# The first norm made in turned layout on VectorE, from a turned copy of x and norms spread through memory

## What was changed

The host also passes x turned, features on partitions. For pairs 2 to 15 the statistics are taken from a copy of x loaded earlier (`xn`), the factor and the shift (448 words for a pair) are written to memory as one row and read back onto all 128 partitions (`norms`), and VectorE makes h1T from the turned x by a product and a sum over 128 x 448. TensorE's transposes and ScalarE's norm and copy of these pairs are gone; pairs 0 and 1 are made as before. The order of the steps moves on TensorE, ScalarE, VectorE and GpSimd: the statistics are now made for pair s + 4, h1T for pair s + 3, GpSimd's biased sum waits for that h1T, the rotation on VectorE stands before the first residual, the first query product before the first y, and the cross transposes between the two halves of the output product. Around the last steps some early tiles are loaded later and some tile work is reordered. The core of the diff:

```diff
@@ -114,6 +115,10 @@
         xs = sb("xs", [T, 2, G, DX])
         h1 = sb("h1", [T, G, D])
         h1T = sb("h1T", [P, HALF, G, T])
+        xn = sb("xn", [T, 2, G, D])
+        xT = sb("xT", [P, 2, HALF, GT])
+        rsnm = sb("rsnm", [T, 2, 2, G])
+        norms = sb("norms", [P, 2, 2, GT])
         tq = sb("tq", [P, 2, HALF, GT])
         tk = sb("tk", [P, 2, HALF, GT])
         qr = sb("qr", [P, HALF, G, T])
@@ -161,9 +166,10 @@
 
         ve = [sb(f"ve{n}", [T, G]) for n in range(3)]
         nmean = [sb(f"nmean{n}", [T, G]) for n in range(3)]
-        rs = {(n, k): sb(f"rs{n}{k}", [T, G]) for n in range(2) for k in range(2)}
-        nm = {(n, k): sb(f"nm{n}{k}", [T, G]) for n in range(2) for k in range(2)}
+        rs = {(1, k): sb(f"rs1{k}", [T, G]) for k in range(2)}
+        nm = {(1, k): sb(f"nm1{k}", [T, G]) for k in range(2)}
         for k in range(2):
+            rs[0, k], nm[0, k] = rsnm[:, k, 0], rsnm[:, k, 1]
             rs[2, k], nm[2, k] = row[:, k, :, C_RSTD], row[:, k, :, C_SHIFT]
 
         frac = sb("frac", [TP, 2, E])
@@ -258,6 +269,13 @@
 
 
 
+
+        def h1T_made(eng, p):
+
+            if isinstance(p, int) and p < 2:
+                eng.wait_ge(a_h1T, p + 1)
+            else:
+                eng.wait_ge(d_h1T, p - 1)
 
         def live(p):
             return not isinstance(p, int) or 0 <= p < NP
@@ -298,6 +316,27 @@
                 sp.dma_start(xs[:, slot, :, E:], x_rows[bass.ds(p * GT, GT), :].rearrange("(g t) d -> t g d", g=G)
                              ).then_inc(l_x[slot], 16)
 
+            def load_stats_x(p, slot):
+                if not isinstance(p, int) or p >= 4:
+                    wait(sp, d_st[0], p - 1)
+                sp.dma_start(xn[:, slot], x_rows[bass.ds(p * GT, GT), :].rearrange("(g t) d -> t g d", g=G)
+                             ).then_inc(l_xn[slot], 16)
+
+            def load_turned_x(p, slot):
+                wait(sp, d_h1T, p - 3)
+                sp.dma_start(xT[:, slot].rearrange("p c n -> p (c n)"), x_turned[bass.ds(p * P, P), :]
+                             ).then_inc(l_xT[slot], 16)
+
+            def spread_norms(p, slot, half):
+
+                sp.wait_ge(g_rs[0], p + 1)
+                with nc.allow_non_contiguous_dma(reason="448 words, to be read back as one row"):
+                    sp.dma_start(row_norms[slot:slot + 1, :].rearrange("o (v g t) -> t (o v) g", v=2, g=G), rsnm[:, slot]
+                                 ).then_inc(s_norms[slot], 16)
+                sp.wait_ge(s_norms[slot], half * 16)
+                sp.dma_start(norms[:, slot].rearrange("p v n -> p (v n)"), row_norms[slot:slot + 1, :].to_broadcast([P, 2 * GT])
+                             ).then_inc(l_norms[slot], 16)
+
             def load_ctx(p, slot):
                 wait(sp, pe_z, (p - 1) * HALF)
                 sp.dma_start(cx[:, slot].rearrange("p g c -> p (g c)"), ctxs[bass.ds(p * P, P), :]
@@ -311,8 +350,13 @@
                                  ).then_inc(l_rows[j % HELD], 16)
 
             def step(s, k, half):
-                if live(s + 1):
-                    load_ctx(s + 1, 1 - k)
+                load_ctx(s + 1, 1 - k)
+                if live(s + 4):
+                    load_stats_x(s + 4, k)
+                if live(s + 3):
+                    spread_norms(s + 3, 1 - k, half + 1 + k)
+                if live(s + 4):
+                    load_turned_x(s + 4, k)
                 if live(s + 3):
                     load_x(s + 3, 1 - k)
                 if isinstance(s, int) and s == 0:
@@ -322,8 +366,7 @@
                     sp.wait_ge(d_row, 1)
                     for n in range(2):
                         sp.wait_ge(s_scat[n], 16 + 16 * G * (EARLY + 1) // 2)
-                    load_rows(0, EARLY_TILES // 2)
-                    load_rows(EARLY_TILES // 2, EARLY_TILES // 2)
+                    load_rows(0, RING)
 
             load_x(0, 0)
             sp.dma_start(cst[:, 0:K_COS], consts[:, 0:K_COS]).then_inc(l_ident, 16)
@@ -331,13 +374,20 @@
             load_x(1, 1)
             sp.dma_start(cst[:, K_COS:], consts[:, K_COS:]).then_inc(l_cst, 16)
             sp.dma_start(wfold[:, :, :, :].rearrange("p a c m -> p (a c m)"), w_fold).then_inc(l_fold, 16)
+            load_stats_x(2, 0)
             sp.dma_start(wout[:, :, :].rearrange("p c m -> p (c m)"), w_out).then_inc(l_out, 16)
             sp.dma_start(bfold[:, :], b_fold).then_inc(l_bfold, 16)
             sp.dma_start(bout[:, :], b_out.to_broadcast([T, DX])).then_inc(l_bout, 16)
+            load_turned_x(2, 0)
+            load_stats_x(3, 1)
             load_ctx(0, 0)
+            spread_norms(2, 0, 1)
+            load_turned_x(3, 1)
             load_x(2, 0)
             steps(sp, step)
             load_ctx(LAST, LAST % 2)
+            sp.wait_ge(pe_xs, LAST * G + 1)
+            load_rows(RING, EARLY_TILES - RING)
 
 
             sp.wait_ge(d_row, 2)
@@ -362,7 +412,7 @@
             def first_product(p, n):
 
                 ps, ready, used = ((ps_q, pe_q, d_tq), (ps_k, pe_k, d_tk))[n]
-                wait(pe, a_h1T, p + 1)
+                h1T_made(pe, p)
                 wait(pe, used, p)
                 for c in range(HALF):
                     m = pe.matmul(ps[:, c], wself[:, n, c], h1T[:, c].rearrange("p g t -> p (g t)"), start=True, stop=True)
@@ -567,20 +617,16 @@
                 cross_scores(s, k, half, 0)
                 cross_scores(s, k, half, 1)
                 first_probs_T(s + 1)
-                if live(s + 2):
-                    first_transposes(s + 2)
                 cross_probs_T(s, 0)
+                first_product(s + 2, 0)
                 first_y(s + 1)
-                if live(s + 2):
-                    first_product(s + 2, 0)
                 cross_probs_T(s, 1)
-                if live(s + 2):
-                    first_product(s + 2, 1)
+                first_product(s + 2, 1)
                 cross_z(s, k)
-                if live(s + 2):
-                    first_v(s + 2)
+                first_v(s + 2)
+                cross_out(s, (0,))
                 cross_transposes(s + 1)
-                cross_out(s)
+                cross_out(s, (1,))
 
             def step_before_last(s, k, half):
                 cross_queries(s)
@@ -611,8 +657,8 @@
                 tile_T(1)
                 cross_probs_T(s, 0)
                 tile_T(2)
+                cross_probs_T(s, 1)
                 tile(1)
-                cross_probs_T(s, 1)
                 ranks(s - 1)
                 cross_z_of(s, k, 0)
                 cross_z_of(s, k, 1)
@@ -654,8 +700,10 @@
 
             tile_T(3)
             tile_T(4)
+            tile(3)
             pe.wait_ge(d_x2, NP)
-            for j in range(3, EARLY_TILES):
+            tile_T(5)
+            for j in range(4, EARLY_TILES):
                 if j + 2 < EARLY_TILES:
                     tile_T(j + 2)
                 tile(j)
@@ -854,7 +897,7 @@
                 tile(j)
                 if j + 3 < EARLY_TILES:
                     tile_norm(j + 3)
-                if j == 5:
+                if j == 7:
                     routing(LAST)
             tile_norm(EARLY_TILES)
             tile_norm(EARLY_TILES + 1)
@@ -880,8 +923,23 @@
                 a.then_inc(d_mv[n], 1)
 
             def first_norm(p, slot, n):
-                dve.wait_ge(l_x[slot], n)
-                norm_sums(p, 0, lambda g: xs[:, slot, g, E:])
+
+                if isinstance(p, int) and p < 2:
+                    dve.wait_ge(l_x[slot], n)
+                    norm_sums(p, 0, lambda g: xs[:, slot, g, E:])
+                else:
+                    dve.wait_ge(l_xn[slot], n)
+                    norm_sums(p, 0, lambda g: xn[:, slot, g])
+
+            def normed_turned(p, slot, half):
+                dve.wait_ge(l_norms[slot], half * 16)
+                dve.wait_ge(l_xT[slot], half * 16)
+                dve.tensor_tensor(xT[:, slot], xT[:, slot],
+                                  norms[:, slot, 0:1].to_broadcast([P, HALF, GT]), ALU.mult).then_inc(d_scaledT, 1)
+                dve.wait_ge(d_scaledT, p - 1)
+                wait(dve, pe_v, p)
+                dve.tensor_tensor(h1T.rearrange("p c g t -> p c (g t)"), xT[:, slot],
+                                  norms[:, slot, 1:2].to_broadcast([P, HALF, GT]), ALU.add).then_inc(d_h1T, 1)
 
             def centred_router():
 
@@ -1141,24 +1199,24 @@
                 cross_min(s, 1)
                 if live(s - 1):
                     route_key(s - 1)
-                if ends_early:
-                    early_tiles()
+                rotate(s + 2, 0)
                 first_residual(s + 1, 1 - k)
                 cross_sum(s)
                 cross_norm(s + 1, 1 - k)
                 norm_means(s + 1, 1)
+                rotate(s + 2, 1)
+                rotated_keys(s + 2)
+                if live(s + 3):
+                    normed_turned(s + 3, 1 - k, half + 1 + k)
+                if live(s - 1):
+                    route_scale(s - 1, 1 - k)
```

(78 more changed lines are left out.)

## The computation

```python
x = x + self_attention(layernorm(x))     # 16 interleaved value groups, rope, causal, scores over all 256 columns
x = x + cross_attention(layernorm(x), ctx)
x = x + top1_of_8_experts(layernorm(x))

def _layernorm(x, axis=-1, eps=1e-05):
    m = jnp.mean(x, axis=axis, keepdims=True)
    v = jnp.var(x, axis=axis, keepdims=True)
    return (x - m) / jnp.sqrt(v + eps)
```

## The kernel as it stood

| | |
|---|---|
| time, median of 3 runs | 316.86 us (316.5 to 316.88) |
| profiled execution | 316.68 us, span 314.9 us |
| TensorE busy | 291.7 us (93%) |
| TensorE weight loads busy | 252.8 us (80%) |
| VectorE busy | 228.9 us (73%) |
| ScalarE busy | 180.8 us (57%) |
| GpSimd busy | 184.3 us (59%) |
| share of TensorE in the chain that ended last | 76% |
| x, transfers of one pair | 224 KB, x16 |
| context, transfers of one pair | 1518 KB, x16 |

### One profiled run, no edit

How to read it: one execution, slowest core, us unless ns; L and a number is a source line. 1 busy time by engine, 2 the same in 40 slices (tenths; PEclk the granted TensorE clock), 3 DMA queues, 4 the chain that set the end, 5 groups by cost and what they waited for, 6 DMA issues and landing times.

```text
span 314.9 us, 7204 instructions
## 1 busy us (share of the span) xinstructions
PE 291.7 (93%) x1850; PEld 252.8 (80%) x1850; DVE 228.9 (73%) x850; ACT 180.8 (57%) x577; POOL 184.3 (59%) x351
## 2 busy tenths in 40 slices
PE   8998999999999999999999999999999997899900
PEld 8886989898989888897989898988887786678800
DVE  2473778797878888888878887888886765857730
ACT  2537566657466666666665757556656565378600
POOL 2522345565747575665756564757566564777772
PEclk9999999999999999999999999999999998899975
DMA  7854494353516252534344262615169020388220
GB/s 253 311 187 172 161 426 115 164 152 126 198 64 224 59 197 59 197 76 180 102 165 142 118 198 75 225 61 198 33 163 299 24 93 34 119 259 262 100 84 13
DMA packets 16279, 47.96 MB, mean 152 GB/s; under 512 B 2711, under 2 KB 11015, under 8 KB 13952
## 3 DMA queue, kind: packets, MB, share of 16 engines
q1 hardware_dynamic: 12464, 38.19, 36.0%
q0 software_dynamic: 3504, 8.96, 8.2%
q10 hardware_dynamic: 288, 0.54, 0.5%
HBM read 38.73 MB, written 9.38 MB: 153 GB/s over the span
## 4 chain that ended last, share of the span: by engine, by line
PE 76%; DMA 6%; issue 5%; DVE 5%; POOL 4%; ACT 2%; POOLq 1%; DVEq 0%; ACTq 0%
PE bank L453 12%; PE bank L436 11%; PE bank L471 8%; PE bank L368 7%; PE bank L424 7%; PE bank L380 5%; PE bank L390 4%; PE bank L404 4%; DMA out<-eo,eid 4%; POOL out L1333 3%; PE bank L443 3%; PE bank L359 2%; DMA routed_rows<-rowx,pos 2%; PE bank L624 2%; PE bank L413 2%
## 5 line engine op out<-in xcount | busy, mean ns | idle before, releaser
L1285 POOL TENSOR_SCALAR ve<-mv 112x2 f32<-112x2 f32 x48 | 10.8, 225 | 74.7 <-DVE mv L879 74.7
L1318 POOL DMA_INDIRECT routed_rows<-rowx,pos x32 | 32.0, 999 | 21.8 <-issue 18.7
L436 PE MATMUL bank<-cx,qt 128*112 128x375 f32 x128 | 43.0, 479 | 0.0
L1333 POOL DMA_INDIRECT out<-eo,eid x35 | 35.0, 1000 | 11.1 <-issue 6.8
L453 PEld LDWEIGHTS bank<-xpT,cx 128*128 128x128 f32 x336 | 39.7, 192 | 0.0
L453 PE MATMUL bank<-xpT,cx 128*128 128x112 f32 x336 | 39.6, 274 | 0.0
L549 PE MATMUL bank<-wexp,ehT 128*128 x140 | 37.3, 394 | 1.9 <-ACT ehT L726 1.9
L436 PEld LDWEIGHTS bank<-cx,qt 128*112 128x112 f32 x128 | 21.3, 176 | 13.4
L471 PE MATMUL bank<-wvo,zT 128*112 128x264 f32 x128 | 31.3, 386 | 0.0
L368 PE MATMUL bank<-h1T,wself 128*128 128x224 f32 x128 | 29.4, 355 | 0.3 <-ACT h1T L690 0.3
L772 ACT ACTIVATE qt<-bank,bqk 128x224 f32<-128x224 f32 x32 | 14.3, 447 | 26.2 <-PE bank L424 26.2
(11 more groups left out here) (146 smaller groups left out, 697.6 us busy)
## 6 DMA issues: line engine op xcount, KB each, us to landing
cx<-in_ctxs SPq DMA_DIRECT2D x16, 1518.0 KB, 6.3
er_rows<-routed_rows SPq DMA_DIRECT2D x35, 130.0 KB, 2.8
xs<-in_x SPq DMA_DIRECT2D x16, 224.0 KB, 2.7
wexp<-in_w_expert SPq DMA_DIRECT2D x1, 2048.0 KB, 8.5
routed_rows<-padt POOLq DMA_DIRECT2D x2, 520.0 KB, 5.3
bexp<-in_b_expert SPq DMA_DIRECT2D x1, 1024.0 KB, 10.5
wfold<-in_w_fold SPq DMA_DIRECT2D x1, 768.0 KB, 6.2
out<-eo,eid POOLq DMA_INDIRECT x35, 2.4
```

Source lines behind the costliest of these rows:

```text
L436: m = pe.matmul(ps_xs[g], qt[:, c, g], cx[:, slot, g, NAT + c * S:NAT + (c + 1) * S], start=(c == 1), stop=(c == 0))
L1318: pool.indirect_dma_start(out=scratch, out_offset=bass.IndirectOffsetOnAxis(ap=pos[:, slot, g:g + 1].bitcast(U32), axis=0), in_=row[:, slo ...
L1333: pool.indirect_dma_start(out=out_rows, out_offset=bass.IndirectOffsetOnAxis(ap=eid[:, k:k + 1], axis=0), in_=eo[:, k], in_offset=None, bo ...
```

## A guess before measuring

TensorE was taken to set the pace of the pipelined middle: 316.9 - 7.8 (transposes) + 1.3 (stalls) + 0.7 (prologue) - 1.0 (drain) = 310.1 us. Predicted 310 us, 305.5 to 315 in 8 of 10 cases.

## On the chip

The edit cost 19.4% of the run time.

The kernel after takes 378.79 us (median of 4 runs, 375.66 to 379.22) against 316.68 us before: ratio 1.194, 95% interval 1.188 to 1.199. The forecast was 310 us. Two of the changed kernels further down (379.7 and 371.5 us) had one slow execution each, 386.7 and 375.4 us, which their medians include and their ratios leave out.

What follows compares the result with a forecast made beforehand.

Steps and rivals of the forecast that it cites:

- The norms' trip through memory has most of a round to land: In the loop: the norms' write and read back would have most of a round to land; no time put in the sum.
- the four transposes of each pair: TensorE, first norm of 14 pairs: removing them gives 14 x 0.56 = 7.8 us if TensorE stays the limit.
- the sign: Whole kernel: faster 0.83, the same 0.05, slower 0.12.
- the 0.48 us: TensorE, one pair's four transposes of the first norm: 0.48 us in the chain, against 0.64 us as a timeline burst.
- The small stalls: In the loop before the cross scores, with little spare VectorE time: about 0.1 us a round, 1.3 us in all.
- The two passes: VectorE's added 128x448 passes out of SBUF: estimated 1.3 us uncontended, up to 3 contended.
- the rival: Loop: passes contended at 3 us, VectorE limits at 15.0 us a round, about 322 us; slower had 0.12.
- VectorE's time as such: In the loop: VectorE's work would come to 13.3 us of a round of 14.1, leaving little spare.
- The last stretch: The drain: its order, with VectorE and GpSimd waiting in turns, may give 1 us.
- The start: The prologue: more transfers and a first pass over pairs 2 and 3 on VectorE, 0.7 us lost.

## Review

### Why the prediction was wrong

The main cause of the slowdown is the norms' trip through memory, and in it the write of 448 single words for each pair. With the write left out and the norms buffer filled by a load that waits for nothing, the kernel takes 320.6 us in place of 378.8; with the trip kept and the same words written as 112 pieces of 16 bytes it takes 327.1 us. Writing the words as single pieces costs 51.7 us of the 62.1. The packet records show how: the last of the 448 words has been moved 1.5 us after the write's issue, and the landing comes 6.0 us later (medians); with 112 pieces it comes 0.6 us later.

**"The norms' trip through memory has most of a round to land" failed, and made 58 of the 62 us.** The forecast put nothing for the trip into its sum, and no duration stood behind it. In one round of the trace the trip took 9.1 us from the write's issue to the read's and 4.5 us for the read; with the powers ahead of it that is 15.2 us, against a round of 14.6 us. It also did not have a round to itself: the statistics of the next pair stand behind this pair's turned norm on VectorE, and its powers behind the biased sum on GpSimd, which waits for that norm. So the trip lay in a loop with itself, and the round went from 14.62 to 18.99 us. Reading the order of two engines in the diff would have shown the loop. The loop alone is not the cost: it is just as closed with the 112 pieces, and the kernel takes 327.1 us, because there the trip is short. The length of a write of 448 single words could not be read from a row of before, and should have widened the range upwards by several us a round.

**The loop was not the only one.** With the statistics and the powers moved ahead of h1T, so that the loop is open by order, the kernel still took 379.2 us: the write, issued 6 us earlier in its round, was waited for 197.2/14 = 14.1 us a pair in place of 8.0, because its words now left behind the context load's packets (7.8 us after issue in place of 1.5) and the landing still came 6.1 us after the last of them. SyncE issues the next context load and the next write behind that wait; that this second loop is what held the round is read from the trace and not tested alone. With the context load on a queue of its own and the old order the kernel took 379.7 us, the write 7.7 us; with both edits, 371.5 us and 12.2 us. Order and queues moved the first part of the write's time about; only other pieces removed the second.

**That the four transposes of each pair come back, 7.8 us in all "if TensorE stays the limit", failed too, and this took the sign: with the trip gone the kernel is still 4 us slower than before and not faster.** In the kernel before with three of the four transposes cut and nothing else changed, the time was 317.3 us, ratio 1.0027 (1.0010 to 1.0045), at an unchanged 14.62 us a round. The instruction behind them needs ScalarE's exponentials, which in one round of the trace ended 0.05 us before it started; TensorE's 100% busy share hid that the transposes were filler. The chain of waits that I read the 0.48 us from follows an engine's own last instruction when nothing is seen to wait, and so shows filler as if it were the limit.

**The small stalls, put at about 0.1 us a round, were too small.** Without the trip the round is 15.01 us. Against a round of before less the transposes' 0.48 us (14.14 us) that is 0.87 us of stall. Two of TensorE's waits add up to about that: 5.1 us in 11 rounds for the exponentials, whose hole is no longer filled, and 4.9 us in 11 rounds for VectorE's first residual, which the new order puts behind 1.2 us of rotation. That such a hole opens is shown by the run with three transposes cut (0.29 us in its timeline). The second is read from the waits, and that the new order causes it is not shown: I did not run the old order of rotation and products with the new norm.

**What held.** The two passes took 0.62 us each, 1.25 us together, for an estimate of 1.3 us. Even with GpSimd's sum let loose beside them they took 0.64 and 0.69 us on average, far from the 3 us of the rival. VectorE's sum of keys, beside which GpSimd's sum ran before, fell from 1.49 to 0.69 us for its two halves once that sum was held back. VectorE's time as such was not short: with one pass left out as well as the trip, the kernel took 319.2 us for 320.6, 1.4 us less where 0.62 us a round would have been about 8.7. The last stretch gained 1.4 us, for 1.0 forecast. The start lost 6.8 us for 0.7 forecast, and nothing of it is left without the trip (pair 0 starts its value product at 35.12 us, before at 35.33): that too was the trip. The rival named in the prediction, contended passes that make VectorE the limit, did not occur; the slowdown came from a term that had been passed over.

### What to carry to other kernels

Before a transfer is put between two engines, find what its source waits for and what waits for its result, through the program order of every engine and of the queue that issues it; if the two meet, the whole trip is paid in each round, however much idle time it seems to have. Look at the pieces of a store to memory and not only at its bytes, and give it a price by them: lay the words of a partition side by side, even if the read has to sort them. And before time is taken off an engine that is busy all the time, look at the instruction behind the piece to be removed: if what it needs ends just before it starts, the piece may be filler. Leave it out alone and measure: here that gave nothing.

### What the runs showed of the hardware

- Two stores of the same 1.8 KB, in 448 pieces of 4 bytes and in 112 of 16, landed 7.8 and 2.5 us after issue (medians). In the trace's packet records a piece of 4 bytes occupies its engine for 8.9 ns on average, which for 448 pieces on 16 engines is 448 x 8.9 / 16 = 0.25 us. In one round of the trace the write is issued at 155.48 us, its last word's packet ends 1.46 us later, no packet of any transfer is recorded in the next 3.8 us, and the landing comes 9.08 us after issue. Over 14 writes the wait behind the last packet is 6.0 us (median), 5.5 to 6.1 us in the runs with another order or queue, and 0.6 us with 112 pieces. So the engines' work on the packets is a small part; what the landing waits for in that time no run here shows.
- The Trainium skill, "DMA: Bandwidth & Descriptors", section "Specifications", says that below 512 B a transfer is done as read-modify-write. Both stores are below that, so the rule by itself does not tell them apart; that each small piece costs a read beside its write would fit the 5.3 us between them, but is not shown. The section "Anatomy of one DMA — SWDGE (gpsimd) path" of the same page of the Trainium skill puts the fixed cost at about 2.0 us, mostly the wait for the memory's receipt. It speaks of transfers that GpSimd issues; the two stores are issued by SyncE. The store in 112 pieces, 2.5 us, is near that figure; the one in 448 is not.
- The slow store slowed what ran beside or behind it. The median landing of the context load went from 6.3 to 9.2 us and that of the x load from 2.7 to 6.2 us; without the store they are 6.7 and 2.7 us. The packets of 1792 bytes (turned x and norms) took 229 ns on average in the kernel after (median 74, longest 2834), 121 ns with 112 pieces and 96 ns without the trip (median 92, longest 252): a few packets waited very long.
- TensorE lost clock where it had waited. From 170.5 to 173.4 us it was busy 1.01 of 2.9 us; from 174.20 to 177.62 us the granted clock stood at the lower of its two levels (1.2 GHz in place of 2.4), and the cross scores there took 830 ns each in place of 478. Over the kernel they averaged 569 ns, 479 before. Between 140 and 180 us the mean clock was 0.96, where TensorE was busy 33.68 of 40 us, against 1.00 before. TensorE is not in the chain that set the round (turned norm, sum, powers, write, read), so this cost follows from the waits there and is not their cause.
